# Six of 24 edge-term steps on VectorE move from the second sum stage to the stage of the first layer's products

## What was changed

Six steps are made in `hidden`: one quarter step behind `three` or `two` of a pair, 24 in all (every pair but the ninth). Their attributes come in one load of 1,500 KB, issued by SyncE behind the load of the bias row and ahead of the loads of the next stage's first two tiles; VectorE waits for it ahead of the first pair's work. One store of 375 KB, which SyncE waits for, ends the stage. `product_and_norm` keeps 18 steps, in tiles 0 to 16 and 18. The new loop around `FIRST_Q` leaves it at 5, as before, so the gathers of edge terms stay at the same tiles.

```diff
 E_FIRST = 26
-E_REST = E_STEPS - E_FIRST
+E_MID = 6
+E_REST = E_STEPS - E_FIRST - E_MID
...
+            at_mid = sb("at_mid", [P, E_MID, ES, D_EDGE], F32, at)
+            ae_mid = sb("ae_mid", [P, E_MID, ES, HEADS], F32, at)
+            prod = sb("prod", [P, 2, ES // 2, D_EDGE], F32, at)
...
                 sp.wait_ge(s_r, 16)
+                sp.dma_start(at_mid[0:EP].rearrange("p t e d -> p (t e) d"), attr).then_inc(s_el, 16)
 
                 for i in range(2):
                     sp.dma_start(flat_tile(i), a_tab[N_BLK + i].rearrange("p (h s) -> p h s", h=N_BLK)).then_inc(s_r, 16)
                 sp.wait_ge(s_r, 48)
+                sp.wait_ge(s_em, 4 * E_MID + 1)
+                sp.dma_start(aeo, ae_mid[0:EP].rearrange("p t e h -> p (t e) h")).then_inc(s_es, 16)
+                sp.wait_ge(s_es, 16)
...
+                def edges(e, n):
+                    h, low = 2 * (n // 2), n % 2 * (ES // 2)
+                    part = slice(low, low + ES // 2)
+                    one = bass.ds(e, 1)
+                    dve.wait_ge(s_em, 4 * e + n + 1)
+                    dve.tensor_tensor(
+                        prod[0:EP], at_mid[0:EP, one, part].to_broadcast([EP, 2, ES // 2, D_EDGE]),
+                        MB[0:EP, h:h + 2][:, :, None, :].to_broadcast([EP, 2, ES // 2, D_EDGE]), ALU.mult).then_inc(s_ep, 1)
+                    dve.wait_ge(s_ep, 4 * e + n + 1)
+                    dve.tensor_reduce(ae_mid[0:EP, one, part, h:h + 2].rearrange("p o e h -> p (o h) e"), prod[0:EP],
+                                      AX.X, ALU.add).then_inc(s_em, 1)
+
+                dve.sem_inc(s_em, 1)
+                dve.wait_ge(s_el, 16)
...
                     for u in range(HU):
                         ahead(HU * i + u, u % 2)
                         three(HU * i + u, u % 2)
+                        edges(i, u)
...
                         two(t, (in_three + u) % 2, HU * i + u)
+                        edges(i + in_three // HU, u)
...
                     two(t, t % 2, t - in_three)
+                    edges(E_MID - 1, t - in_three - looped)
...
             FIRST_Q = (at_tile[-1] + 1 - NOV) // QUAD + 2
+            while any(ends[FIRST_Q + n // 2 - 2] + 6 + n % 2 < columns[n] + 3 for n in range(KC)):
+                FIRST_Q += 1
...
-                    act.dma_start(at_in[0:EP, e % 3], attr[:, (E_FIRST + e) * ES:(E_FIRST + e + 1) * ES, :]
+                    act.dma_start(at_in[0:EP, e % 3], attr[:, (E_FIRST + E_MID + e) * ES:(E_FIRST + E_MID + e + 1) * ES, :]
```

More of the change, by code:

```diff
@@ L1144, in hidden @@
             own = sem("d_own", at)
+            s_el = sem("d_el", at)
+            s_ep = sem("d_ep", at)
+            s_em = sem("d_em", at)
+            s_es = sem("d_es", at)
+            at_mid = sb("at_mid", [P, E_MID, ES, D_EDGE], F32, at)
+            ae_mid = sb("ae_mid", [P, E_MID, ES, HEADS], F32, at)
+            prod = sb("prod", [P, 2, ES // 2, D_EDGE], F32, at)
+            attr = edge_attr.rearrange("(p e) d -> p e d", p=EP)[:, E_FIRST * ES:(E_FIRST + E_MID) * ES, :]
+            aeo = ae_tab[0:N_EDGES * HEADS].rearrange("(p e h) -> p e h", p=EP, h=HEADS)[
+                :, E_FIRST * ES:(E_FIRST + E_MID) * ES, :]
             A2 = sb("A2", [P, 2, PAIR, D], F32, at)
@@ L1321, in _ @@
                     two(t, t % 2, t - in_three)
+                    edges(E_MID - 1, t - in_three - looped)
+                assert in_three // HU + looped // HU + 1 == E_MID and NP2 - in_three - looped == HU
         stage(hidden)
@@ L1608, in edges_out @@
                     act.wait_ge(s_ed, e + 1)
-                    act.dma_start(aeo[:, (E_FIRST + e) * ES:(E_FIRST + e + 1) * ES, :], ae_o[0:EP, e % 3]
+                    act.dma_start(aeo[:, (E_FIRST + E_MID + e) * ES:(E_FIRST + E_MID + e + 1) * ES, :], ae_o[0:EP, e % 3]
                                   ).then_inc(s_es[e % 3], 16)
```

## The program it belongs to

```python
# layer 1
h = relu(layernorm(x))
agg = segment_sum(h[src], dst) / maximum(cnt, 1)
h1 = relu(agg @ W1l.T + h @ W1r.T + b1)
h2 = segment_sum(h1[src], dst) / maximum(cnt, 1) @ W2l.T + h1 @ W2r.T + b2 + h
x = x + layernorm(h2) * gamma + beta
# layer 2
h = relu(layernorm(x)); x_l = (h @ W).reshape(N, 4, 32)
e = (edge_attr @ W_edge).reshape(-1, 4, 32)
a_edge = einsum("ehc,hc->eh", e, att_edge)        # 200000 x 4
logits = leaky_relu(a_src[src] + a_dst[dst] + a_edge)
out = segment_sum(softmax_by_dst(logits) * x_l[src], dst) + bias
x = x + out
```

## The kernel as it stood

| what | value |
|---|---|
| median of 3 runs | 3611.41 us |
| the profiled execution's own time | 3606.2 us |
| its span | 3604.4 us |
| busy over the span: TensorE, VectorE, ScalarE, GpSimd | 82%, 72%, 35%, 54% |
| 880 to 980 us (`hidden`): TensorE busy / VectorE busy | 99.28 / 46.10 of 100 us |
| 990 to 1140 us (tiles with edge steps) | 138.94 / 130.81 of 150 us |
| 1140 to 1225 us (tiles with the last edge steps) | 70.09 / 67.87 of 85 us |
| 1225 to 1500 us (tiles without) | 260.45 / 124.91 of 275 us |
| granted TensorE clock in these four stretches | 0.98, 0.95, 0.90, 0.98 |

### Profiler output for the unedited kernel

How to read it: one execution, slowest core, us unless ns; L and a number is a source line. 1 busy time by engine, 2 the same in 40 slices (tenths; PEclk the granted TensorE clock), 3 DMA queues, 4 the chain that set the end, 5 groups by cost and what they waited for, 6 DMA issues and landing times. The chain is left out here.

```text
span 3604.4 us, 67019 instructions
## 1 busy us (share of the span) xinstructions
PE 2945.1 (82%) x21816; PEld 2464.1 (68%) x21816; DVE 2603.3 (72%) x7447; ACT 1247.7 (35%) x2571; POOL 1934.5 (54%) x1971
## 2 busy tenths in 40 slices
PE   5799999999998899888777777777777777777774
PEld 5566666677876778677676667666676666766664
DVE  4789999996488644577676666766676666766667
ACT  4455555665454566522221222222222222211120
POOL 5430101152102233277777777777777777777773
PEclk7699999999999999866666666666666666666666
DMA  5233333474078798622222222222222222222225
GB/s 169 85 130 149 134 135 139 160 171 153 14 250 235 226 273 261 205 55 55 56 55 55 55 55 56 55 55 55 55 55 55 55 55 55 56 55 54 55 55 96
DMA packets 150466, 378.32 MB, mean 105 GB/s; under 512 B 39080, under 2 KB 87776, under 8 KB 141780
## 3 DMA queue, kind: packets, MB, share of 16 engines
q0 software_dynamic: 66640, 129.84, 18.5%
q1 hardware_dynamic: 42120, 217.23, 16.1%
q10 hardware_dynamic: 41372, 26.95, 2.6%
HBM read 255.78 MB, written 119.69 MB: 104 GB/s over the span
## 5 line engine op out<-in xcount | busy, mean ns | idle before, releaser
L2096 POOL DMA_INDIRECT G<-x_tab,idx x1611 | 1531.2, 950 | 490.8 <-issue 490.8
L2186 PE MATMUL pu<-MSG,OH 128*128 128x140 f32 x3282 | 628.2, 353 | 0.4 <-DVE ACC L2283 0.4
L2283 DVE TENSOR_TENSOR ACC<-pu,ACC 128x140 f32 x1641 | 485.0, 296 | 142.8 <-PE pu L2186 89.3
L2117 ACT COPY OHT<-pt 128x512 f32<-128x512 f32 (+1 forms) x432 | 236.6, 558 | 985.0 <-PE pt L2162 984.7
L942 PE MATMUL psR<-SPL,AE 128*128 128x384 bf16 x3038 | 571.2, 329 | 0.0
L2186 PEld LDWEIGHTS pu<-MSG,OH 128*128 128x128 f32 x3282 | 561.8, 247 | 3.5 <-DVE ACC L2283 1.1
L909 ACT CAST AE<-psA 128x784 bf16<-128x784 f32 x496 | 397.6, 813 | 319.7 <-PE psA L932 318.4
L2175 PE MATMUL px<-ADG,OHT 128*128 128x4 f32 x3240 | 460.9, 269 | 0.0
L2175 PEld LDWEIGHTS px<-ADG,OHT 128*128 128x128 f32 x3240 | 432.9, 210 | 10.4
L2208 PE MATMUL pc<-ident,L 128*60 128x128 f32 x108 | 42.2, 391 | 453.8 <-DVE L L2351 453.8
L1024 DVE TENSOR_TENSOR OHL<-iol,LH 128x1024 bf16<-128x1024 bf16 (+1 forms) x496 | 394.4, 795 | 22.7 <-PE psA L932 19.5
(11 more groups left out here) (421 smaller groups left out, 3905.4 us busy)
## 6 DMA issues: line engine op xcount, KB each, us to landing
a_tab<-AE SPq DMA_DIRECT2D x62, 1568.0 KB, 5.8
AE<-a_tab SPq DMA_DIRECT2D x60, 800.0 KB, 6.0
AE<-a_tab SPq DMA_DIRECT2D x60, 768.0 KB, 7.5
G<-x_tab,idx POOLq DMA_INDIRECT x1611
at_in<-in_edge_attr SPq DMA_DIRECT2D x26, 250.0 KB
room<-in_edge_attr ACTq DMA_DIRECT2D x24, 250.0 KB
ae_t<-room ACTq DMA_DIRECT2D x13, 256.0 KB, 6.1
AE<-ae_t SPq DMA_DIRECT2D x1, 3328.0 KB, 11.6
```

Source lines behind the costliest of these rows:

```text
L2096: pool.indirect_dma_start(G[:, u % 4, j, :], None, x_tab, bass.IndirectOffsetOnAxis(ap=idx[:, u % 4, j:j + 1], axis=0)).then_inc(s_g[u % 4 ...
L2117: act.copy(OHT[:, 4 * n:4 * n + w, :].rearrange("p a b -> p (a b)"), pt[:, n % 2, 0:w * P]).then_inc(s_te, 1)
L2186: mm = pe.matmul(pu[:, k[0], k[1]:k[1] + MW], OH[:, u % 4, j, :], MSG[:, u % 2, j, :], start=True, stop=True)
L2283: dve.tensor_tensor(a, pu[:, k[0], k[1]:k[1] + MW][:, None, :], a, ALU.add).then_inc(s_c, 1)
```

## A guess before measuring

VectorE was taken to be late in the second sum stage, TensorE to set the first-layer stage's pace; -14 + 1 + 2.5 + 7 made about 3.5 us faster: 3608 us, between 3600 and 3616.

## Measured

The kernel needs nearly the same time, 0.29% more.

The changed kernel takes 3624.44 us, the median of 16 runs (3613.43 to 3633.9), beside 3614.76 us of the kernel before in 17 runs. The ratio is 1.0029, with a 95% interval from 1.0017 to 1.0041: the change makes the kernel slower, by about 10.5 us by the ratio (the two medians differ by 9.7 us). The profiled execution has a span of 3616.7 us, 12.3 us more than before.

What follows compares the result with a forecast made beforehand.

Steps and rivals of the forecast that it cites:

- The landing of the load: Start of the first-layer stage: load lands near 890, TensorE would want the fourth mean near 888.4, costing 2 to 3 us.
- The prediction's rival: First-layer start: load lands near 899, TensorE stands 10 us, first-kind pairs lose 0.4 us each: 3618 us; no own chance given.
- The gain of 14 us in the second sum stage: Tiles 19 to 26 without edge steps: nine tiles take 72.7 in place of 86.6 us, about 14 us gained.
- The pairs of the first kind: First-layer stage: quarter steps exceed VectorE's wait by perhaps 0.15 us in each of eight pairs, 1 us.
- The end of the stage: First-layer stage's end: two quarter steps of 1.45 us, then a 375 KB store of some 4 us, about 7 us together.

## Afterwards

### Why the prediction was wrong

The measured outcome: 0.29% slower (1.0017 to 1.0041), about 10.5 us, where 3.5 us faster was forecast. The main cause is the load of the edge attributes at the start of the first-layer stage. It covers 125 partitions and runs on five of the 16 DMA engines, so that even alone it took 14 us from its issue to VectorE's next work, and 21 us with the next stage's two tile loads behind it; TensorE, which sets the pace there, stands for 17.3 us. With the same load issued as 112 and 13 partitions, and nothing else changed, VectorE's wait fell from 22.55 to 10.45 us, the stage from 131.4 to 119.2 us, and the kernel from 1.0029 to 1.0000 of the time before.

- **The landing of the load: a load of half a tile takes 7.5 us, so this one lands near 890 and TensorE stands for 2 to 3 us.** This is the step that failed. The bytes were compared and the shapes were not: the price came from a transfer of 128 partitions, which runs on all 16 engines at 431 GB/s, and was put on one of 125, which ran at 135 GB/s when it had the queue to itself, with a DMA share of 0.32. The stop was 17.3 us, near seven times the term. The page "DMA: Bandwidth & Descriptors" of the Trainium skill has the rule in its section "Why a DMA increments its semaphore by 16 and not by 1": the number of engines is the largest up to 16 that divides the slowest dimension of both source and destination, which makes five of 125. The traces agree, by the shares of 0.31 and 0.32.
- **The prediction's rival: the load shares the queues with the tile loads behind it, lands near 899, and the kernel takes 3618 us.** The direction was right, and the reason was a part of it. Holding the tile loads back until the load had landed took 7 us off the wait; the other 14 us were the load alone. While both kinds of load were under way the 16 engines together moved 216 to 245 GB/s, about half of the 431 of the tile loads alone.
- **The gain of 14 us in the second sum stage.** Right. Tiles 18 to 61 took 345.5 in place of 361.3 us, a gain of 15.8, and with the six steps left out altogether the kernel took 0.9970 of the time before (0.9957 to 0.9983), about 11 us less.
- **The pairs of the first kind (the first nine, split into three pieces): 1 us for quarter steps that are a little too long for VectorE's idle time.** Too small. TensorE's steps over the pairs, from the one behind the stop's to the last with a transpose, took 81.1 us in place of 77.9, and the 3.2 us lie in the pairs of this kind. A term was missing: in three of them the mean that VectorE prepares behind the quarter step fell together with an addition on GpSimd and took 0.96 in place of 0.42 us (last section).
- **A term that the sum didn't have: the clock after the stop.** TensorE's granted clock stood at 0.50 while it waited, and its first step afterwards took 6.5 us (906.13 to 912.60) in place of 3.9: 2.6 us that the prediction had put at nothing.
- **The end of the stage: 7 us.** Near. From TensorE's last transposes to the next stage it took 19.2 in place of 11.3 us, 7.9 more. VectorE's wait at the very end, for the store of 375 KB, was 6.0 us in place of 0.4, where the store was priced at 4; it has 125 partitions too, and split in the same way the wait was 3.3.

The account of the first-layer stage: +17.3 for the stop, +2.6 for the clock behind it, +3.2 for the pairs, +7.9 at the end and -1.3 at its start (where the granted clock happened to be 1.00 in this trace and 0.80 in that of before) make the 29.7 us by which it grew. Against it stand 15.8 us of gain. With the stop at 10.4 us, as it was with the load alone on the queue, and the end at 7.9, the prediction's own sum would have been -14 + 1 + 10.4 + 7.9, about 5 us slower: the price by shape turns its sign.

What stays open: the stretch up to tile 18 of the sum stage took between 156 and 168 us in six traces with the same code, and the transfers ran at half their rate while both kinds of load were under way. No run tells why.

### What to carry to other kernels

Price a transfer by its shape before its bytes: look in the windows for the DMA share beside the rate, and take the price of a transfer with the same number of partitions. Then ask what else is in flight beside it: here the two tile loads cost it another 7 us. A partition count that has no large divisor up to 16 can be worth splitting (112 + 13 for 125). When work moves to a stage with idle time on its engine, the idle time pays for the work alone; its first load and last store stand in the open at the two ends of the stage, and here they cost more than the move gained.

### What the runs showed of the hardware

The late load was the surprise: a share of 0.32 and 135 GB/s for 125 partitions with nothing beside it, against 1.01 and 431 GB/s for 128. With both kinds under way it was 216 GB/s at a share of 0.98 (893 to 896).

The second was a mean that took twice its time. VectorE's and GpSimd's timeline of the kernel after, two pairs:

```profile
920.90 0.41 DVE L1274 TENSOR_TENSOR A<-SUMS,RCNT 128x256 f32 x1
...
925.33 0.96 DVE L1274 TENSOR_TENSOR A<-SUMS,RCNT 128x256 f32 x1
...
926.34 0.14 PEld L1229 LDWEIGHTS pt<-ident,A 128*128 128x128 f32 x1 [1.14 <-DVE A L1274]
```

```profile
921.39 0.73 POOL L1185 TENSOR_TENSOR H<-H,b2all 128x256 f32 x1 [4.12 <-ACT H L1191]
925.28 0.72 POOL L1185 TENSOR_TENSOR H<-H,b2all 128x256 f32 x1 [3.17 <-ACT H L1191]
...
942.76 1.01 POOL L1185 TENSOR_TENSOR H<-H,b2all 128x256 f32 x1 [3.17 <-ACT H L1191]
```

At 925.28 GpSimd's addition begins 0.05 us ahead of the mean, and the mean takes 0.96 us; it ends 1.01 us after the addition began, and the two alone take 0.72 and 0.41, or 1.13 one after the other. At 920.90 no addition is under way and the mean takes 0.41. TensorE waits 1.14 us for the late one. There are three such pairs. In a fourth the mean begins at 942.78, 0.02 us behind the addition, and here the addition is the long one: it takes 1.01 us, and the mean its 0.41. The Trainium skill's page "Trainium Architecture — The Big Picture", in "What this means for kernel authors", says that VectorE and GpSimd contend for a shared port pair by an exclusive lock, not by sharing its rate. These rows come near to that (one of the two keeps its own time, and both together take 1.01 us of the 1.13), but no run here took the addition away to test it. TensorE's steps over two pairs took 8.7 us (917.60 to 926.34) in this stretch in place of 7.8.
